# Three homes for weighed rows, and rows turned by DMA in the last stage

**Trace summary.** The page is one execution under the profiler, slowest core; times in us unless marked ns, Lnnn a source line. Parts: engine busy times, 40 slices in busy tenths (PEclk is TensorE's granted clock), DMA queues, the critical chain, the costliest instruction groups (busy, mean ns, idle before and its releaser), DMA issues. The chain is left out here.

```text
span 9127.7 us, 210912 instructions
## 1 busy us (share of the span) xinstructions
PE 8298.8 (91%) x72068; PEld 4822.1 (53%) x72068; DVE 5825.8 (64%) x11625; ACT 4557.1 (50%) x7066; POOL 3768.5 (41%) x4974
## 2 busy tenths in 40 slices
PE   4466669999999999999999999999999999899999
PEld 3333335555555555555555555555555555477777
DVE  7889986667766666667666666677666764122222
ACT  3476765555555555555555555555555554111111
POOL 0056654444444444444444444444444443111111
PEclk7666679999999999999999999999999999899999
DMA  9952136656666666655666666566666666566665
GB/s 367 342 201 106 61 109 165 168 159 158 165 158 170 171 166 168 162 159 158 161 165 170 170 165 167 157 159 164 160 171 170 169 160 167 159 243 240 240 238 186
DMA packets 934928, 1618.35 MB, mean 177 GB/s; under 512 B 552456, under 2 KB 572936, under 8 KB 933904
## 3 DMA queue, kind: packets, MB, share of 16 engines
q1 hardware_dynamic: 840880, 1318.82, 47.0%
q0 software_dynamic: 93152, 287.65, 13.4%
HBM read 1103.63 MB, written 407.16 MB: 166 GB/s over the span
## 5 line engine op out<-in xcount | busy, mean ns | idle before, releaser
L864 PE MATMUL e_y<-e_xt,e_w 128*128 128x512 f16 x14520 | 3531.1, 381 | 20.6 <-issue 11.1
L1181 POOL TENSOR_TENSOR a_pl<-a_p,a_ph 128x512 f16<-128x512 f32 x1024 | 1289.9, 1261 | 2464.9 <-ACT a_ph L955 2464.0
L954 ACT ACTIVATE a_p<-a_sc,a_escale 128x512 f32<-128x512 f32 x1882 | 1295.4, 688 | 1964.2 <-PE a_sc L721 1932.5
L1347 DVE TENSOR_REDUCE a_nmax<-a_mx 128x2 f32<-128x512 f32 x2048 | 1402.9, 687 | 1266.7 <-PE a_mx L738 1255.5
L864 PEld LDWEIGHTS e_y<-e_xt,e_w 128*128 128x128 f16 x14520 | 1373.1, 98 | 1406.6 <-issue 52.3
L890 PE MATMUL e_y<-e_w,e_yt 128*128 128x512 f16 x7480 | 1819.0, 379 | 29.2 <-DVE e_yt L1505 17.1
L955 ACT ACTIVATE a_ph<-a_sc,a_escale 128x512 f16<-128x512 f32 x1882 | 1285.8, 683 | 0.0
L890 PEld LDWEIGHTS e_y<-e_w,e_yt 128*128 128x128 f16 x7480 | 705.2, 97 | 788.8 <-DVE e_yt L1505 42.2
L738 PE MATMUL a_mx<-a_ks,a_qs 96*128 96x256 f16 x4096 | 842.0, 289 | 197.8 <-DVE a_nmax L1347 196.8
L721 PE MATMUL a_sc<-a_qs,a_ks 128*128 128x512 f16 x1882 | 740.9, 394 | 159.1 <-ACT a_ph L955 141.4
L1368 DVE TENSOR_TENSOR a_pl<-a_p,a_ph 128x512 f16<-128x512 f32 x1024 | 755.0, 737 | 147.3 <-ACT a_ph L955 146.1
(11 more groups left out here) (208 smaller groups left out, 10638.9 us busy)
## 6 DMA issues: line engine op xcount, KB each, us to landing
e_w<-w_parts SPq DMA_DIRECT2D x935, 512.0 KB, 3.4
h_w<-w_parts SPq DMA_DIRECT2D x425, 512.0 KB, 6.6
w_parts<-w_parts SPq DMA_DIRECT2D x136, 512.0 KB, 4.9
a_x<-in_x SPq DMA_DIRECT2D x64, 1024.0 KB, 6.3
a_xres<-in_x SPq DMA_DIRECT2D x64, 1024.0 KB, 6.3
out<-a_xres SPq DMA_DIRECT2D x64, 1024.0 KB, 8.2
xn_parts<-a_xhl SPq DMA_DIRECT2D x64, 1024.0 KB, 8.3
xn_parts<-e_xg SPq DMA_DIRECT2D x56, 1024.0 KB, 13.3
```

Of the source, the lines that this page charges most:

```text
L864: last = pe.matmul(Y[:, bank, :], w1r[:, t % RING, h, pw, :], xT[:, px, h, :], start=r == 0, stop=r == 3 * HT - 1)
L954: act.activation(PF[:, q, :], src, ACT.Exp, scale=escale[:, sp_:sp_ + 1])
L1181: pool.tensor_tensor(PL[:, kv % 2, q // 2, q % 2, :], PF[:, q, :], PH[:, kv % 2, q // 2, q % 2, :], ALU.subtract).then_inc(n["p_low"], 1)
L1347: dve.reduce_max(nmax[:, half, kv * G + 2 * gp:kv * G + 2 * gp + 2], MX[:, q % 2, :, :], AX.X, negate=True).then_inc(n["maxed"], 1)
```

**Starting point.**

| What | Value |
| --- | --- |
| median of 3 runs (lowest to highest) | 9140.56 us (9139.34 to 9143.66) |
| the profiled execution, its span | 9129.42 us, 9127.7 us |
| TensorE busy, share of the span | 8298.8 us, 91% |
| TensorE busy from 1800 to 7800 us (mixed loop), granted clock | 5855.25 of 6000 us, 0.99 |
| TensorE busy from 8000 to 9000 us (last stage), granted clock | 969.39 of 1000 us, 1.00 |
| ScalarE's weighing (L1044) waiting for a scatter-add, 1800 to 7900 us | 311.0 us, 69 times, longest 6.8 us |
| first tanh of a block (L1019) waiting for TensorE, all 55 | 97.4 us |
| TensorE transposes in the last stage (L1845), 8000 to 9000 us | 672, 51.2 us busy |

**Task.**

```python
x = x + xattn(layernorm(x), ctx, ctx)        # per batch, softmax over 256 keys
h = layernorm(x)                             # 16384 rows of 1024
w, ids = top_k(h @ router_w.T, 2); w = softmax(w)
# for each row, and each of its two experts e (I = 704):
gate, up = split(h @ w1[e].T)                # 1024 -> 2 * 704
y = (silu(gate) * up) @ w2[e].T              # 704 -> 1024
x = x + sum of w * y over the two experts
```

**Patch.** In the mixed loop a chunk's weighed rows go to one of three places: chunks 0 and 3 to the first row buffer, chunk 1 to the second, and chunk 2 to `th`, the buffer of tanh. The first tanh of a block waits for the scatter-add that read `th`. In the last stage the transposes on TensorE, and the copies of their results by VectorE, go; SyncE issues DMA transposes of the gathered rows instead, behind a block's loads of first weights.

```diff
+        def rows_of(c):
+            return th[:, :, :].rearrange("p a b -> p (a b)") if c == 2 else rows[:, c % 3, :]
+
+        def rows_were_out(eng, blocks, done):
+            at_least(eng, rows_out[0], blocks * 32)
+            settle(eng, done)
+            for s in (1, 2):
+                at_least(eng, rows_out[s], blocks * 16)
...
                 if o == 0:
                     act.wait_ge(scl_in[slot], (m - slot) * 8 + 16)
+                    at_least(act, rows_out[2], m * 16)
                     act.activation(th[0:HALF, 0, :], Y[0:HALF, mpar, :], ACT.Tanh, scale=scl[0:HALF, slot, 3:4])\
                         .then_inc(tanh_done, 1)
...
                 if half == 0:
-                    at_least(act, rows_out[c % 2], m * 32 + 16 * (c // 2))
-                act.activation(rows[:, c % 2, half * (H // 2):(half + 1) * (H // 2)], Y[:, (mpar + FT + g) % 2, :],
+                    if c % 3 == 0:
+                        at_least(act, rows_out[0], m * 32 + 16 * (c // 3))
+                    else:
+                        at_least(act, rows_out[c], m * 16)
+                    if c == 2:
+                        act.wait_ge(low, m * IT + IT)
+                act.activation(rows_of(c)[:, half * (H // 2):(half + 1) * (H // 2)], Y[:, (mpar + FT + g) % 2, :],
                                ACT.Copy, scale=gate[:, c:c + 1]).then_inc(weighed, 1)
...
-                    in_=rows[:, c % 2, :], in_offset=None, compute_op=ALU.add).then_inc(rows_out[c % 2], 16)
+                    in_=rows_of(c), in_offset=None, compute_op=ALU.add).then_inc(rows_out[c % 3], 16)
...
+            def turn(b, c):
+                sp.wait_ge(x_in[c], b * 16 + 16)
+                settle(sp, sp_passed)
+                sp.dma_start_transpose(xT[:, :, :, c * P:(c + 1) * P].rearrange("p a t s -> p (a t) s"),
+                                       xg[:, c, :]).then_inc(turned[c], 16)
...
                     for j in range(FT):
                         sp.wait_ge(y1_there, i * FT + (j + 1))
                         load_w1(j, e)
+                    for c in range(TT):
+                        turn(i + 1, c)
...
             def one(i):
-                pe.wait_ge(x_there, i * GR + GR)
+                for c in range(TT):
+                    pe.wait_ge(turned[c], i * 16 + 16)
...
                 for g in range(GR):
-                    if more(i):
-                        turn(pe, i + 1, g)
                     c, half = g // 2, g % 2
```

More of the change, by code:

```diff
@@ L457, in fuse @@
         scattered = sem("scattered")
-        rows_out = [sem("e_rows_out0"), sem("e_rows_out1")]
+        rows_out = [sem("e_rows_out0"), sem("e_rows_out1"), sem("e_rows_out2")]
         xg_in = [sem("e_xg_in0"), sem("e_xg_in1")]
@@ L604, in load_slots @@
                 settle(sp, sp_passed)
-                for s in range(2):
-                    at_least(sp, rows_out[s], (m - 1) * 32)
+                rows_were_out(sp, m - 1, sp_passed)
                 settle(sp, sp_passed)
@@ L1137, in add_rows @@
                     pool.wait_ge(n["x1_stored"], (m + 8) * 16)
-                    for s in range(2):
-                        at_least(pool, rows_out[s], m * 32)
+                    rows_were_out(pool, m, passed)
                 settle(pool, passed)
@@ L1233, in _ @@
             pool.wait_ge(scattered, 64 * B)
-            for s in range(2):
-                pool.wait_ge(rows_out[s], 32 * MAIN)
+            rows_were_out(pool, MAIN, passed)
         @block.vector
@@ L1703, in run_experts @@
         y2 = ps(f"{stage}_y2", [P, 2, H // 2], F32)
-        tr = ps(f"{stage}_tr", [P, 2, HT, P], F16)
         rows_out = sem(f"{stage}_rows_out")
@@ L1713, in run_experts @@
         idx_y_in = sem(f"{stage}_idx_y_in")
-        passed = sem(f"{stage}_passed")
+        passed, sp_passed = sem(f"{stage}_passed"), sem(f"{stage}_sp_passed")
         cleared = sem(f"{stage}_cleared")
-        turned, x_there = sem(f"{stage}_turned"), sem(f"{stage}_x_there")
+        turned = [sem(f"{stage}_turned{c}") for c in range(BLOCK // P)]
         y1_there = sem(f"{stage}_y1_there")
@@ L1767, in _ @@
             for c in range(TT):
-                sp.wait_ge(x_in[c], 16)
+                turn(0, c)
             for j in range(1, FT):
@@ L1817, in one @@
                     pool.wait_ge(idx_x_in, i * 16 + 32)
-                    pool.wait_ge(turned, i * GR + GR)
+                    for c in range(TT):
+                        pool.wait_ge(turned[c], i * 16 + 16)
                     settle(pool, passed)
@@ L1837, in _ @@
             pool.wait_ge(rows_out, n_blocks * 16 * TT)
[L1839 to L1847, removed]
         @block.tensor
@@ L1851, in _ @@
             pe.wait_ge(cleared, 2)
-            for g in range(GR):
-                turn(pe, 0, g)
             def one(i):
-                pe.wait_ge(x_there, i * GR + GR)
+                for c in range(TT):
+                    pe.wait_ge(turned[c], i * 16 + 16)
                 for j in range(FT):
@@ L1918, in _ @@
         def _(dve):
[L1919 to L1925, removed]
             def low_of(i, m):
@@ L1959, in one @@
                     outs = slice(half * (H // 2), (half + 1) * (H // 2))
-                    if more(i):
-                        turn_out(i + 1, g)
                     dve.wait_ge(y2_there, i * GR + (g + 1))
```

**Effect.** The changed kernel takes 9596.19 us (median of four runs, 9588.62 to 9599.46), the kernel before beside it 9139.95 us: a ratio of 1.05, with a 95% interval of 1.0482 to 1.0518. The change costs 456 us.

What follows compares the result with a forecast made beforehand. The prediction took TensorE to bound the kernel in both places changed. Its terms, 475 us of waits plus 60 of slower products less 70 and 40 of gains, gave +425 us: 9560 us, range 9400 to 9670.

Steps and rivals of the forecast that it cites:

- ScalarE would stand 10.5 us a block at tanh: Mixed loop: a block's first tanh waits for the third scatter-add before it, holding in-order ScalarE 10.5 us.
- TensorE would wait 8.8 us a block, 475 us in all: Mixed loop: TensorE's next score product waits 8.8 us for exponentials behind tanh; 475 us over 54 blocks.
- Slower products behind each gap would cost 60 us: Mixed loop: TensorE runs slower after each gap at tanh; 60 us allowed.
- The last stage would win about 40 us: Last stage: four turns of 0.45 us in each of 25 blocks leave TensorE; about 40 us gained.
- the gain of weighing without a wait: Mixed loop: with three homes the weighing no longer waits; some 70 of TensorE's 88.7 us of waits go.
- main term: Mixed loop: TensorE waiting for the exponentials behind the stalled tanh, 475 us over 54 blocks.
- The forecast's other side: Mixed loop: third scatter-add lands before TensorE needs the exponentials behind tanh; about 9030 us, chance of faster 0.07.
- both gains: Some 70 us from weighing without waits in the mixed loop, about 40 us from DMA turns in the last stage.

**Why the prediction was right, and where a term of it was not.**

The main cause of the loss: the buffer of tanh, as third home of weighed rows, is free only when the third scatter-add of a block has landed, which GpSimd issues behind the four slot scatters at the end of a step. ScalarE, which takes its instructions in order, stands at the first tanh of the next block (587.4 us over 52 blocks), and the exponentials that TensorE needs stand behind it. With that wait alone added to the kernel before, it took 9650.23 us instead of 9124.38 us. With the scatter-add moved ahead of the slot scatters, the waits for exponentials fell from 417.5 to 5.1 us and the changed kernel from 9596.19 to 9250.59 us, its loss against the kernel before from 456 to 126 us. The Trainium skill, PSUM — Partial Sum Buffer, section "Engine vs sequencer instructions", says that the queues of ScalarE, VectorE and GpSimd are strict FIFO; the trace agrees, as the exponentials of a score product that was long there (5113.52) ran only at 5125.40 us, behind the tanh of 5124.08.

Point by point, the forecast of 9560 us (9400 to 9670) against the measured 9596.19 us:

- ScalarE would stand 10.5 us a block at tanh: 11.3 us measured. The landing time used, 7.9 us, was that of the kernel before; the scatter-adds from tanh's buffer took 10.2 us (median).
- TensorE would wait 8.8 us a block, 475 us in all: 417.5 us measured, 7.7 us a block, with nearly all the other waits for exponentials gone; 8.1 us a block with the wait alone. The term was some 60 us too large.
- Slower products behind each gap would cost 60 us: TensorE was busy 96 us longer for the same products, at a mean clock of 0.96 instead of 1.00; right in kind and too small.
- The last stage would win about 40 us: 43 us by the traces, 39 us with the last stage alone changed.
- The step that failed: "I take some 70 us of that as gone", the gain of weighing without a wait. The waits at the weighing did go (330.6 us of ScalarE before, none after). But the last of four DMA turns (transposes) of the next block's rows, one for each chunk, lands only after TensorE has run out of the products of the block before. In both kernels SyncE issued it 2.93 us before TensorE ended the block's last second product (within 0.2 us in 52 of 54 blocks), and it took 4.93 us to land before and 5.04 us after (medians), so it is not a slower turn. In the kernel before, late exponentials held TensorE meanwhile; in the changed one it gets there sooner and waits for the turn instead: 101.4 us instead of 9.4 us. From the issue of that turn to the next block's first product it is 319 us in all before and 316 us after. So the freed time, which is about the 98.8 us of waits for exponentials in the mixed loop before, was given back almost whole. Beside the kernel before with the wait at tanh alone (7007.5 us for the 54 steps, in one run) the changed one's 6980.0 us are 27.5 us less, not 70.

Those errors go against each other: of the mixed loop's 494 us, 465 had been forecast. That the total came so close is in part luck. Of the waits for exponentials, less the gain, 405 us had been forecast and 319 us came; the 92 us of new waits for turned rows, which the forecast did not have, and 36 us more of slower products made up for it. The way of the sum was right in its main term, not in the gain. The forecast's other side missed by that step too: were the third scatter-add to land in time, it said, both gains would stand, at about 9030 us. With it moved ahead no first tanh waited for it, and the kernel took 9250.59 us.

It follows that the loss is not only one of order. With the third scatter-add early, that last turn took 7.4 us to land (median) instead of 5.04, while this scatter-add now ran beside it, as that of chunk 1 had done already. TensorE waited 214.0 us for turned rows, and the kernel stayed 126 us over the one before. The order alone did not mend that: with the turn issued earlier as well the kernel took 9531.21 us, and with the two scatter-adds also held until the turn had landed 9366.14 us, as the first tanh then waited again.

**What to carry to other kernels.**

A buffer lent to a second use takes over the waits of its first: before lending, look up when the borrower's last reader lands and what the owner's engine does next in its program, since an in-order engine passes that wait on to all that stands behind it. And a wait that goes is worth only what lies between it and the next one: look, in the same place of the trace, at how long before its use the next input lands. Where two DMAs end close to the same deadline, try them apart as well as early: here the turn came late when the scatter-add was issued earlier.

**What the runs showed of the hardware that was not expected.**

A DMA turn of 128 rows and two scatter-adds that are in flight together can slow each other far. In the kernel before, the fourth turn of a block landed in 4.93 us and the scatter-adds of chunks 1 and 2 in 8.0 and 8.3 us (medians). With the turn issued 3.2 and 5.8 us ahead of these two scatter-adds (medians), and right behind a 1 MB load and a 1 MB store, they landed in 17.5 and 17.7 us and TensorE had the turned rows 22.1 us after the issue (medians); in one step, with 24.4, 24.6 and 28.4 us, the DMA engines showed full and moved 76 to 124 GB/s. It was milder with the scatter-adds issued 5.5 and 2.8 us ahead of the turn, and the load and the store 8 to 9 us ahead: the turn took 7.4 us and the scatter-add of chunk 1 no longer than before (7.8 us). Holding the scatter-adds until the turn had landed took TensorE's 474.5 us of waits for it away, and the turn landed in 10.2 us; the load and the store were still beside it. The Trainium skill, DMA: Bandwidth & Descriptors, section "Issuing engines are not separate DMA queues", states that transfers started by SyncE and by GpSimd run on the same 16 DMA engines and interleave there; the traces agree that they meet, by these landing times. What in the engines makes them so much slower together stays open.
